# Three moves inside the eight-step attention round: score products of step 3, output products of step 6, and the split of the new keys

## The chip, the cores and the metric

One core of a Trainium2 chip runs the whole program, one launch. Its engines (TensorE or PE, VectorE or DVE, ScalarE or ACT, GpSimd or POOL, and SyncE or SP, which issues transfers) run their own instruction streams and meet only at semaphores. The metric is the device time of one execution in microseconds; the median of three is what is compared.

## The reference

The program is a stack of four layers on 64 sequences of 32 tokens by 512; the change touches only the attention of the fourth:

```python
q = rope(rmsnorm(x @ Wq.T))         # 32 query heads of 128
k = rope(rmsnorm(x @ Wk.T))         # 8 key heads, each shared by 4 query heads
v = x @ Wv.T
k_all = concat([k_cache[pages], k]) # 512 cached keys and 32 new ones
v_all = concat([v_cache[pages], v])
scores = (q @ k_all.T) * SCALE      # cached keys past the length are masked
probs  = softmax(scores)
o = (probs @ v_all) @ Wo.T
```

Around it stand a per-sequence matrix product, low-rank layers, a feed-forward layer and, last, a low-rank layer that adds into the result.

## The kernel before, in words

All matrix products are made of three float16 products: every factor is kept as a high and a low half (`mm3`, lines 96 to 100; its three matmuls appear in the profile as L98, L99 and L100). Hence every value that is to be a factor is first rounded by ScalarE into the high half, and VectorE then subtracts to get the low half.

The attention (lines 806 to 1422) runs 64 rounds: 4 groups of two key heads (`HP`) by 16 tiles of 128 tokens (`NT`). One round `n` works on four sequences with two key heads each, so it has 8 items, one for each step `j`. The running number of an item is `m = 8 n + j`. Each engine has a hand-written list of work for one step (the function `step` of each engine); the first and the last round are written out, and the 62 between are a loop. No scheduler rearranges anything: the order of the lines is the order of the engine.

The item that a step works on differs by operation, as the items are pipelined. In step `j` the engines do:

- PE (line 1395): `weigh(m-1)`, the product of probabilities and values for the item before (15 matmuls; the first waits for ScalarE's copy of the transposed probabilities, `pt_ev`); `score(m+2)`, queries by cached keys (3 matmuls); `turn_probs(m)`, 10 transposes of the probabilities; `turn_keys(m+3)`, 8 transposes of cached keys; then `write_out`, the output projection of the round before, in portions (2 heads in step 4, 1 in step 5, 2 in step 6, 3 in step 7), and a `slot`.
- ACT (line 1119): `exps(m+1)` (waits for the negative row maximum, `neg`), squares for the norm in steps 1 to 3, `o_evac(m-1)`, `prob_hi(m+1)` (waits for the reciprocal of the sum, `rec`), `pt_evac(m)` (lines 1108 and 1109), `kt_evac(m+3)` and a `slot`.
- DVE (line 1234): `sums(m+1)` (lines 1164 and 1166, ends with `rec`), `scores(m+2)` (line 1155 copies the scores of the new keys from SN to SS, line 1156 adds the mask and takes the maximum, line 1159 makes `neg`), `o_evac(m-1)` (line 1175), `prob_lo(m+1)` (line 1170, the low half of the probabilities), masks, and a `slot`.
- POOL (line 1012): the rotation of keys and queries (`rotate`, lines 978 to 992: an addition L985, a power L988, a product L992), and the gathers of cached keys and values (a mark L965 and an indirect DMA L966).

The slots prepare the next round's queries and new keys. PE's slot 0 to 2 project; slot 3 transposes the rotated new keys (TK); slots 4 and 5 transpose the two halves of the rotated queries (TQ); slot 6 multiplies queries by new keys (`KN,QT` in the profile, 24 matmuls) and waits for `qt_lo`, which VectorE gives when it has split the second half of the queries (L1218, after ScalarE's L1095). ScalarE's slot 3 rounds the new keys (L1092), VectorE's slot 3 subtracts (L1214, semaphore `kn_lo`). VectorE's `rope` (lines 1196 to 1198) does three rotations per round, in slots 0, 1 and 2; the third one belongs to the second half of the queries. Slots 0 to 2 of ACT and DVE run one step later than PE's. The first portion of `write_out` waits for `kn_lo`, because it writes the bank that held the new keys.

The lines that matter for the order of the work around the change:

```python
if j == 6 and not first:                # PE, lines 1399 to 1404
    write_out(n - 1, WO_HEADS[j])
if j == 6 and not last:
    slot(n, j, n + 1)
if not (last and j >= J - 2):
    score(m + 2, n if j < J - 2 else n + 1, (j + 2) % J)
```

Of the kernel before, what the change touches and what calls it, by code (L numbers as in the profile page):

```python
# [805 lines left out]
def attention(nc, a, dram, res, banks, halves, Y):  # L806
# [12 lines left out]
    J = 2 * BT  # L819
# [8 lines left out]
    with ExitStack() as ctx:  # L828
# [50 lines left out]
        with nc.Block() as block:  # L879
# [152 lines left out]
            WO_HEADS = {4: (0, 1), 5: (2,), 6: (3, 4), 7: (5, 6, 7)}  # L1032
# [112 lines left out]
            def _(dve):  # L1145
# [15 lines left out]
                def sums(m, j):  # L1161

                    dve.wait_ge(s["exp"], m + 1)
                    dve.tensor_scalar(st[:, j % 2, 3:4], st[:, j % 2, 2:3], 1.0 / PSC, None, ALU.mult).then_inc(s["sum"], 1)
                    dve.wait_ge(s["sum"], m + 1)
                    dve.reciprocal(st[:, j % 2, 4:5], st[:, j % 2, 3:4]).then_inc(s["rec"], 1)  # L1166

                def prob_lo(m, j):
                    dve.wait_ge(s["ph_hi"], m + 1)
                    dve.scalar_tensor_tensor(PH[:, j % 2, 1, :], SS[:, j % 2, :], st[:, j % 2, 4:5], PH[:, j % 2, 0, :],  # L1170
                                             ALU.mult, ALU.subtract).then_inc(s["prob"], 1)

                def o_evac(n, m, j):
                    dve.wait_ge(s["o_hi"], m + 1)
                    dve.scalar_tensor_tensor(outputs(n, 1, j), OB[j % 2][:, P:2 * P].rearrange("p (h t) -> p h t", h=HR), 1.0 / PSC,
                                             outputs(n, 0, j), ALU.mult, ALU.subtract).then_inc(s["o_lo"], 1)
# [57 lines left out]
                def step(n, j, first, last):  # L1234
                    m = n * J + j
                    if not (last and j == J - 1):
                        sums(m + 1, j + 1)
                    if j == 6 and not last:
                        slot(n, j, n + 1)
                    if not (last and j >= J - 2):  # L1240
                        scores(m + 2, (j + 2) % J, n + 1 if j < J - 2 else n + 2)
                    if not (first and j == 0):
                        o_evac(n if j > 0 else n - 1, m - 1, (j - 1) % J)
                    if not (last and j == J - 1):
                        prob_lo(m + 1, j + 1)
                    if not last:
                        if j == 0:
                            dve.wait_ge(s["mask_ok"], n * BT + BT)
                            lengths(n + 1)
                        for b in {0: (0,), 1: (1,), 7: (2, 3)}.get(j, ()):  # L1250
                            mask(n + 1, b)
                    if j in (1, 2, 3) and not last:
                        slot(n, j - 1, n + 1)
                    if j in (3, 4, 5) and not last:
                        slot(n, j, n + 1)
                    if j == 7 and not first:
                        y_add(n - 1)
# [5 lines left out]
                def mask(n, b):  # L1263

                    dve.wait_ge(s["lc_ok"], n + 1)
                    dve.tensor_scalar(MK[:, b, :], iota[:, :], lcol[:, b:b + 1], -BIG, ALU.is_ge, ALU.mult).then_inc(s["mask_ok"], 1)
# [18 lines left out]
            def _(pe):  # L1285
# [12 lines left out]
                def score(m, n, j):  # L1298
                    b, v = j // 2, j % 2
                    pe.wait_ge(s["kt_ev"], m + 1)  # L1300
                    if v == 0 or j == 1:
                        pe.wait_ge(s["qt_lo"], n * 2 + 1 + v)
                    if not (isinstance(m, int) and m < 2):
                        pe.wait_ge(s["ttr"], m - 1)
                    mm3(pe, SB[j % 2][:, :], lambda h: QT[:, h, j, :],
                        lambda h: KT[:, j % 2, h, :], True, True).then_inc(s["s_mm"], 1)
# [31 lines left out]
                def write_out(n, heads):  # L1338

                    if heads[0] == 0:  # L1340
                        pe.wait_ge(s["o_lo"], n * J + J)
                        pe.wait_ge(s["wo_in"], n // NT * (16 * len(WO_RANGE)) + 16 * len(WO_RANGE))

                        pe.wait_ge(s["kn_lo"], NR if isinstance(n, int) and n >= NR - 2 else n + 3)
                        pe.wait_ge(s["y_add"], n + 1)
                    for q in heads:
                        last = mm3(pe, PB[1][:, :], lambda h: OT[:, ds(n % 2, 1), h, q, :].rearrange("p o t -> p (o t)"),
                                   lambda h: wo[:, h, q, :], q == 0, q == QH - 1)
                    if heads[-1] == QH - 1:
                        last.then_inc(s["wo_mm"], 1)  # L1350

                def slot(n, j, nn):
                    first = isinstance(nn, int) and nn == 0
                    g = nn % NT

                    if j == 0:
                        pe.wait_ge(s["wkv_in"], nn // NT * (16 * len(WKV_RANGE)) + 16 * len(WKV_RANGE))
                        if not first:
                            pe.wait_ge(s["sn_ev"], nn)
                        project(nn, PB[0], wkv, 0, g).then_inc(s["kv_mm"], 1)  # L1360
                    if j == 1:
                        pe.wait_ge(s["wq_in"], nn // NT * (16 * len(WQ_RANGE)) + 16 * len(WQ_RANGE))
                        if not first:
                            pe.wait_ge(s["kn_lo"], nn)
                            if not isinstance(nn, int):
                                pe.wait_ge(s["y_add"], nn - 1)
                        project(nn, PB[1], wq, 0, g).then_inc(s["q_mm"], 1)
                    if j == 2:
                        pe.wait_ge(s["rope"], nn * 3 + 1)
                        pe.wait_ge(s["vh_lo"], nn + 1)  # L1370
                        project(nn, PB[0], wq, WQ, g).then_inc(s["q_mm"], 1)
                    if j == 3:
                        pe.wait_ge(s["roped"], nn * 3 + 1)
                        pe.wait_ge(s["rope"], nn * 3 + 2)
                        for h in range(2):
                            last = pe.transpose(PB[1][:, h * P:(h + 1) * P], TK[:, h * HD:(h + 1) * HD], res["identf"][:, :])
                        last.then_inc(s["kn_mm"], 1)
                    if j in (4, 5):
                        pe.wait_ge(s["roped"], nn * 3 + j - 2)
                        if j == 4:  # L1380
                            pe.wait_ge(s["rope"], nn * 3 + 3)
                        else:
                            pe.wait_ge(s["qt_lo"], nn * 2 + 1)
                        for h in range(HR):
                            last = pe.transpose(PB[0][:, h * P:(h + 1) * P], TQ[:, j - 4, h * HD:(h + 1) * HD], res["identf"][:, :])
                        last.then_inc(s["qt_mm"], 1)
                    if j == 6:
                        pe.wait_ge(s["qt_lo"], nn * 2 + 2)
                        for i in range(J):
                            b, v = i // 2, i % 2  # L1390
                            last = mm3(pe, PB[0][:, i * S:(i + 1) * S], lambda h: QT[:, h, i, :],
                                       lambda h: KN[:, h, v, S * b:S * b + S], True, True)
                        last.then_inc(s["sn_mm"], 1)

                def step(n, j, first, last):
                    m = n * J + j
                    if not (first and j == 0):
                        weigh(m - 1, n if j > 0 else n - 1, (j - 1) % J)
                    if j == 6 and not first:
                        write_out(n - 1, WO_HEADS[j])  # L1400
                    if j == 6 and not last:
                        slot(n, j, n + 1)
                    if not (last and j >= J - 2):
                        score(m + 2, n if j < J - 2 else n + 1, (j + 2) % J)
                    turn_probs(m, j)
                    if not (last and j >= J - 3):
                        turn_keys(m + 3, n if j < J - 3 else n + 1, (j + 3) % J)
                    if j in (4, 5, 7) and not first:
                        write_out(n - 1, WO_HEADS[j])
                    if j < 6 and not last:  # L1410
                        slot(n, j, n + 1)
# [280 lines left out]
```

## Time and profile before

| what | value |
|---|---|
| median of three executions | 3044.91 us (3041.35 to 3046.58) |
| the profiled execution's own time | 3042.99 us |
| its span, first to last instruction | 3041.2 us |
| mean granted TensorE clock | 0.966 of full speed |
| busy share PE, DVE, ACT, POOL | 90%, 72%, 69%, 38% |

The profile has a row for each group of like instructions in order of time: start in us from the start of the span, length in us, engine, line, operation, what it writes and reads, and the count. In brackets stands the idle time of the engine just before, and what ended it. A matmul row ends when its result has left the array, so a following matmul starts before that end. ScalarE and VectorE rows overlap a little in the same way. Register and semaphore instructions are not shown as work.

### The profile page before, as it was taken

Reading aid. Unit: us, or ns where it says so; the run is one execution under the profiler, and the core shown is the slowest. Engines: PE = TensorE matmul, PEld = TensorE weight load, DVE = VectorE, ACT = ScalarE, POOL = GpSimd, SP = SyncE. Lnnn points to the kernel's source line nnn. Section 1 sums busy time; section 2 is a strip of 40 time slices with the busy share of each in tenths; the row PEclk is TensorE's granted clock in tenths of the full one; section 3 lists DMA queues with packets and bytes.
Section 4 is the critical chain, followed back from the end, with each engine's and each line's share of the span. In section 5 each row is a group of like instructions: output and inputs, shape, how many; then the busy total and the mean of one; then the engine's idle time right before and its main releaser. Section 6 shows DMA issues by size and latency. Waiting matters only on the chain. (4 is left out here: it accounts for less than half of the span.)

```text
span 3041.2 us, 86515 instructions
## 1 busy us (share of the span) xinstructions
PE 2732.7 (90%) x27500; PEld 1822.3 (60%) x27500; DVE 2187.8 (72%) x6029; ACT 2085.4 (69%) x5577; POOL 1163.0 (38%) x1735
## 2 busy tenths in 40 slices
PE   1778778699999999899999998999999899999997
PEld 1344444366666666666666666666666666666663
DVE  5666666577777777677777776777777677777764
ACT  4545545377777777677777776777777677777772
POOL 4010110244444444344444444444444344444422
PEclk7899889799999999999999999999999999999999
DMA  4546545633333343333333433333334433333324
GB/s 176 187 144 212 169 156 170 226 116 114 114 119 122 117 161 119 130 126 114 119 123 114 155 122 131 116 114 126 116 114 155 141 114 114 121 121 120 121 86 135
DMA packets 116658, 408.20 MB, mean 134 GB/s; under 512 B 16338, under 2 KB 41234, under 8 KB 83090
## 3 DMA queue, kind: packets, MB, share of 16 engines
q0 software_dynamic: 38720, 273.17, 26.4%
q1 hardware_dynamic: 77906, 134.63, 13.4%
q8 instruction: 16, 0.26, 0.0%
q14 instruction: 16, 0.13, 0.0%
HBM read 352.17 MB, written 47.19 MB: 131 GB/s over the span
## 5 line engine op out<-in xcount | busy, mean ns | idle before, releaser
L1102 ACT ACTIVATE PH<-SS,st 128x544 f16<-128x544 f32 x512 | 382.6, 747 | 153.3 <-DVE st L1166 153.2
L1155 DVE COPY SS<-SN 128x32 f32<-128x32 f32 x512 | 183.9, 359 | 404.2 <-PE bank L100 383.2
L98 PE MATMUL bank<-PT,KV 128*128 128x128 f16 x2048 | 373.5, 221 | 82.9 <-ACT PT L1109 60.8
L1170 DVE SCALAR_TENSOR_TENSOR PH<-SS,st,PH 128x544 f16<-128x544 f32 x512 | 440.9, 861 | 1.2 <-ACT PH L1102 1.2
L1060 ACT ACTIVATE SS<-SS,st 128x544 f32<-128x544 f32 x512 | 390.1, 762 | 0.0
L1156 DVE CUSTOM_DVE_ANT_0 SS<-bank,MK,mnew 128x512 f32<-128x512 f32 x512 | 380.4, 743 | 0.0
L1316 PEld LDWEIGHTS bank<-ident,PH 128*128 128x128 f16 x4096 | 286.1, 98 | 147.4 <-issue 54.6
L1108 ACT ACTIVATE PT<-bank 128x512 f32<-128x512 f32 x512 | 302.9, 592 | 103.9 <-PE bank L1317 103.8
L99 PE MATMUL bank<-PT,KV 128*128 128x128 f16 x2048 | 371.5, 220 | 0.0
L100 PE MATMUL bank<-PT,KV 128*128 128x128 f16 x2048 | 371.5, 220 | 0.0
L1316 PE MATMUL bank<-ident,PH 128*128 128x128 f16 x4096 | 342.4, 220 | 6.4 <-DVE PH L1170 1.3
L1074 ACT ACTIVATE junk<-bank 128x128 f32<-128x128 f32 x640 | 177.3, 277 | 237.6 <-PE bank L100 221.9
L1295 PE MATMUL bank<-ident,KV 128*128 128x128 f16 x4096 | 315.2, 220 | 0.7 <-ACT KT L1056 0.7
L1056 ACT ACTIVATE KT<-bank 128x512 f32<-128x512 f32 x512 | 310.0, 606 | 6.7 <-PE bank L1295 6.4
L966 POOL DMA_INDIRECT KV<-kv_split,ic x256 | 266.5, 1041 | 112.5 <-issue 111.5
L965 POOL TENSOR_TENSOR mark<-power 128x1 f32<-128x1 f32 x256 | 74.7, 292 | 605.6 <-PE bank L100 595.4
L98 PE MATMUL bank<-W,x3T 128*128 128x512 f16 x768 | 294.2, 383 | 13.1 <-DMA W<-w_split 13.1
L99 PE MATMUL bank<-W,x3T 128*128 128x512 f16 x768 | 293.8, 383 | 0.0
L100 PE MATMUL bank<-W,x3T 128*128 128x512 f16 x768 | 293.6, 382 | 0.0
L98 PEld LDWEIGHTS bank<-PT,KV 128*128 128x128 f16 x2048 | 200.6, 98 | 146.9 <-ACT PT L1109 88.4
L1295 PEld LDWEIGHTS bank<-ident,KV 128*128 128x128 f16 x4096 | 252.8, 99 | 1.5 <-ACT KT L1056 1.0
L985 POOL TENSOR_TENSOR TK<-TK,T 128x256 f32<-128x256 f32 x64 | 46.4, 725 | 515.8 <-DVE T L1198 515.8
(279 smaller groups left out, 7631.5 us busy)
## 6 DMA issues: line engine op xcount, KB each, us to landing
bg_raw<-in_bulk SPq DMA_DIRECT2D x75, 512.0 KB, 4.2
w_split<-bg_split SPq DMA_DIRECT2D x80, 256.0 KB
W<-w_split SPq DMA_DIRECT2D x40, 512.0 KB, 5.5
kv_split<-bg_split SPq DMA_DIRECT2D x128, 128.0 KB
VN<-VH SPq DMA_DIRECT2D x256, 32.0 KB, 1.8
YT<-in_x SPq DMA_DIRECT2D x5, 1024.0 KB, 6.4
x_rows<-X SPq DMA_DIRECT2D x4, 1024.0 KB, 4.3
KV<-kv_split,ic POOLq DMA_INDIRECT x256, 5.8
```

Of the source, the lines that this page charges most:

```text
L98: pe.matmul(psum, left(0), right(0), start=first, stop=False, skip_group_check=True)
L99: pe.matmul(psum, left(0), right(1), start=False, stop=False, skip_group_check=True)
L100: return pe.matmul(psum, left(1), right(0), start=False, stop=last, skip_group_check=True)
L966: pool.indirect_dma_start(KV[:, b, :, :].rearrange("p c n -> p (c n)"), None, kv_rows, bass.IndirectOffsetOnAxis(ic[:, b:b + 1], 0)).then_ ...
L1056: act.activation(KT[:, j % 2, :, :].rearrange("p h k -> p (h k)").bitcast(F32), KTB[:, :], ACT.Copy).then_inc(s["kt_ev"], 1)
L1060: act.activation(SS[:, j % 2, :], SS[:, j % 2, :], ACT.Exp, bias=st[:, j % 2, 1:2], scale=SC, accum_out=st[:, j % 2, 2:3]).then_inc(s["exp ...
L1102: act.activation(PH[:, j % 2, 0, :], SS[:, j % 2, :], ACT.Copy, scale=st[:, j % 2, 4:5]).then_inc(s["ph_hi"], 1)
L1108: act.activation(PT[:, j % 2, :, 0:CL].bitcast(F32), PTB[:, :].rearrange("p (h k) -> p h k", h=2), ACT.Copy).then_inc(s["pt_ev"], 1)
L1156: dve.tensor_tensor_reduce(SS[:, j % 2, 0:CL], SB[j % 2][:, :], MK[:, j // 2, :], 1.0, mnew[:, j:j + 1], ALU.add, ALU.max, st[:, j % 2, 0: ...
L1170: dve.scalar_tensor_tensor(PH[:, j % 2, 1, :], SS[:, j % 2, :], st[:, j % 2, 4:5], PH[:, j % 2, 0, :], ALU.mult, ALU.subtract).then_inc(s[ ...
L1295: last = pe.transpose(halves[2][:, (h * CC + c) * P:(h * CC + c + 1) * P], KV[:, b, c, k0:k0 + HD], res["ident"][:, :])
L1316: pe.transpose(halves[3][:, (h * CC + c) * P:(h * CC + c + 1) * P], PH[:, j % 2, h, c * P:(c + 1) * P], res["ident"][:, :])
```

## The change

PE: in step 3 `score(m+2)` moves from ahead of `turn_probs` to behind `turn_keys`. In step 6 the portion of `write_out` moves from ahead of the products of slot 6 to behind `turn_keys`, where the other steps have it. DVE: in step 3 `scores(m+2)` moves from ahead of `o_evac` and `prob_lo` to behind them, and slot 3 (the low half of the new keys) moves ahead of slot 2's rotation. No instruction is added or removed.

```diff
@@ VectorE, step
-                    if not (last and j >= J - 2):
+                    if j != 3 and not (last and j >= J - 2):
                         scores(m + 2, (j + 2) % J, n + 1 if j < J - 2 else n + 2)
                     if not (first and j == 0):
                         o_evac(n if j > 0 else n - 1, m - 1, (j - 1) % J)
                     if not (last and j == J - 1):
                         prob_lo(m + 1, j + 1)
+                    if j == 3:
+                        scores(m + 2, j + 2, n + 1)
...
+                    if j == 3 and not last:
+                        slot(n, 3, n + 1)
                     if j in (1, 2, 3) and not last:
                         slot(n, j - 1, n + 1)
-                    if j in (3, 4, 5) and not last:
+                    if j in (4, 5) and not last:
                         slot(n, j, n + 1)
@@ TensorE, step
-                    if j == 6 and not first:
-                        write_out(n - 1, WO_HEADS[j])
                     if j == 6 and not last:
                         slot(n, j, n + 1)
-                    if not (last and j >= J - 2):
+                    if j != 3 and not (last and j >= J - 2):
                         score(m + 2, n if j < J - 2 else n + 1, (j + 2) % J)
                     turn_probs(m, j)
                     if not (last and j >= J - 3):
                         turn_keys(m + 3, n if j < J - 3 else n + 1, (j + 3) % J)
-                    if j in (4, 5, 7) and not first:
+                    if j == 3:
+                        score(m + 2, n, j + 2)
+                    if j in WO_HEADS and not first:
                         write_out(n - 1, WO_HEADS[j])
```

## Rows read from the trace of the kernel before

**Rows 1.** The page: busy time of the engines over the span.

```profile
PE 2732.7 (90%) x27500; PEld 1822.3 (60%) x27500; DVE 2187.8 (72%) x6029; ACT 2085.4 (69%) x5577; POOL 1163.0 (38%) x1735
```

**Rows 2.** What TensorE waited for, 640 to 2930 us: total, times, longest.

```profile
PE bank L98 <- ACT PT L1109: 55.1, 124, 0.5
```

**Rows 3.** Timeline of TensorE, steps 3 to 7 of one round.

```profile
1505.76 0.61 PE L1295 MATMUL bank<-ident,KV 128*128 128x128 f16 x8
1506.20 0.39 PE L1376 MATMUL bank<-identf,TK 128*128 128x128 f32 x2
1507.07 0.23 PE L98 MATMUL bank<-PT,KV 128*128 128x128 f16 x1 [0.48 <-ACT PT L1109]
...
1509.94 0.39 PE L98 MATMUL bank<-W,OT 128*128 128x512 f16 x1 [0.21 <-issue]
...
1511.68 0.22 PE L98 MATMUL bank<-PT,KV 128*128 128x128 f16 x1
...
1513.42 0.38 PE L1316 MATMUL bank<-ident,PH 128*128 128x128 f16 x4
...
1515.53 0.23 PE L98 MATMUL bank<-PT,KV 128*128 128x128 f16 x1
...
1517.67 0.18 PE L98 MATMUL bank<-KN,QT 128*128 128x32 f16 x1
...
1519.48 0.61 PE L1295 MATMUL bank<-ident,KV 128*128 128x128 f16 x8
1520.50 0.23 PE L98 MATMUL bank<-PT,KV 128*128 128x128 f16 x1 [0.41 <-ACT PT L1109]
```

**Rows 4.** Timeline of ScalarE, steps 3 and 4 of the same round.

```profile
1503.99 0.28 ACT L1074 ACTIVATE junk<-bank 128x128 f32<-128x128 f32 x1 [0.77 <-PE bank L100]
...
1505.61 0.75 ACT L1102 ACTIVATE PH<-SS,st 128x544 f16<-128x544 f32 x1
...
1506.73 0.29 ACT L1109 ACTIVATE PT<-bank 128x128 f32<-128x128 f32 x1
...
1507.62 0.79 ACT L1060 ACTIVATE SS<-SS,st 128x544 f32<-128x544 f32 x1
...
1509.98 0.75 ACT L1102 ACTIVATE PH<-SS,st 128x544 f16<-128x544 f32 x1 [1.32 <-DVE st L1166]
```

**Rows 5.** Timeline of VectorE, steps 2 to 4 of the same round.

```profile
1501.57 0.78 DVE L1170 SCALAR_TENSOR_TENSOR PH<-SS,st,PH 128x544 f16<-128x544 f32 x1
...
1505.40 0.18 DVE L1155 COPY SS<-SN 128x32 f32<-128x32 f32 x1 [1.53 <-PE bank L100]
...
1506.28 0.15 DVE L1159 TENSOR_SCALAR st<-st 128x1 f32<-128x1 f32 x1
...
1506.64 1.46 DVE L1170 SCALAR_TENSOR_TENSOR PH<-SS,st,PH 128x544 f16<-128x544 f32 x1
...
1508.95 0.41 DVE L1198 TENSOR_TENSOR T<-bank,tab 128x256 f32<-128x256 f32 x1
1509.28 0.41 DVE L1214 TENSOR_TENSOR KN<-bank,KN 128x256 f16<-128x256 f32 x1
...
1509.78 0.16 DVE L1166 RECIPROCAL st<-st 128x1 f32<-128x1 f32 x1
1509.98 1.36 DVE L1155 COPY SS<-SN 128x32 f32<-128x32 f32 x1
```

**Rows 6.** Timeline of GpSimd, steps 2 to 4 of the same round.

```profile
1501.61 0.78 POOL L965 TENSOR_TENSOR mark<-power 128x1 f32<-128x1 f32 x1 [0.16 <-POOL ic L955]
...
1506.47 1.04 POOL L992 TENSOR_TENSOR TQ<-TQ,rstd 128x512 f32<-128x512 f32 x1
...
1510.01 1.28 POOL L985 TENSOR_TENSOR TQ<-TQ,T 128x512 f32<-128x512 f32 x1
```

**Rows 7.** Timeline of TensorE, step 6 of the first round (no output products there).

```profile
632.19 0.23 PE L98 MATMUL bank<-PT,KV 128*128 128x128 f16 x1 [0.49 <-ACT PT L1109]
...
633.89 0.19 PE L98 MATMUL bank<-KN,QT 128*128 128x32 f16 x1 [0.69 <-DVE QT L1218]
```

## The prediction, made before the changed kernel was run

> **What bounds the kernel now.** I read the page first: TensorE is busy for 90% of the span, VectorE and ScalarE for some 70%, GpSimd for 38% [rows 1]. So a round can shorten only where TensorE waits, and the second view is the list of its waits: 124 times, twice in each of the 62 looped rounds, it waits for ScalarE's copy of the transposed probabilities, 55.1 us in all [rows 2]. The third is TensorE's timeline of one round, to see where these waits stand; the fourth the other engines' timelines, to see who is late there. The rounds repeat this pattern, so one stands for all. Below, times are us after 1500.
>
> A matmul row ends later than the engine is free: eight key transposes last 0.61 us by their row, but the next operation starts 0.44 after them, 5.76 to 6.20 [rows 3]. So each idle time in brackets is 0.16 to 0.17 longer in truth, and I reckon from start to start. TensorE then waits in four places: before weigh(3), at 7.07; before the first output products, at 9.94, by 0.21 + 0.16 = 0.37; briefly before the probability transposes of step 5, at 13.42; and before weigh(6), where it was free at 19.48 + 0.44 = 19.92 and started at 20.50, by 0.58 [rows 3].
>
> **The change, part by part.** All moved instructions exist before, at their known prices; what counts is who waits.
>
> *Score products of step 3 (TensorE).* Three matmuls pass the 18 transposes, and all lie before weigh(3). That wait ends with ScalarE's second copy, at 6.73 + 0.29 = 7.02; ScalarE has worked without a pause since 3.99, when the query projection released its squares [rows 4]. It reaches the copy only after squares, output rounding and prob_hi(4); transposes that are ready 0.65 earlier don't help it. So weigh(3) stays at 7.07: gain 0. The scores themselves come 1.0 later, which costs nothing on TensorE; what they cost on VectorE follows.
>
> *VectorE in step 3.* Before, it copied the new scores at 5.40, as soon as TensorE had them, and gave the row maximum (neg) at 6.28 + 0.15 = 6.43, in time that it otherwise spends waiting for ScalarE [rows 5]. Now it first waits for prob_hi(4), which ends at 5.61 + 0.75 = 6.36 [rows 4]. prob_lo(4) then starts at 6.39. It lasts 0.78 in step 2, but 1.46 in step 3, where GpSimd's product runs from 6.47 to 7.51 [rows 5, 6]: the two engines keep each other out, and in step 2 it is GpSimd's mark that stretches to 0.78 [rows 6]. The copy of scores(5), right behind prob_lo, has the same weakness: in step 4 it lasts 1.36 in place of 0.18, until 0.05 after GpSimd's addition ends [rows 5, 6]. So either prob_lo goes first, to 7.17, GpSimd's held product (1.04 long) runs until about 8.1, and the copy ends at 8.15; or GpSimd goes first, prob_lo ends at 8.10 as before and the copy at 8.20. From the copy's end to neg takes 6.43 - 5.58 = 0.85. So neg(5) comes at 9.00 or 9.05, in place of 6.43. I take 9.00: prob_lo leads by 0.08 here, and in step 2 it won with 0.04 [rows 5, 6].
>
> The Trainium skill (SBUF — State Buffer, section Who interferes with whom) says that VectorE with two SBUF inputs, or in a two-port mode, and a reading GpSimd lock one port pair, and the one that starts first has it for its whole instruction. By that rule neg(5) is at 9.00 and the sum 3110; the copy of step 4, however, started 0.03 ahead of GpSimd by its row and lost, and if the row's habit holds for prob_lo as well it is 9.05 and 3113.
>
> Behind neg on VectorE stand the new keys' split (0.41) and rotation three. The split ends at 9.41 in place of 9.28 + 0.41 = 9.69. The output products started 0.25 after it, so they start at 9.66, a gain of 0.28. But the rotation ends 1.26 after the split (as 9.36 after 8.10), at 10.67; rec(5) another 0.25 later (9.94 after 9.69), at 10.92, in place of 9.94 [rows 5]. ScalarE's exps(5), which started at 7.62, now waits for neg until 9.03; with 0.79 and a short read it is done by 9.9, before VectorE needs it. Queued behind it on ScalarE are the output rounding, prob_hi(5) and the copy for weigh(4). prob_hi(5) waited for rec even before, by 1.32 [rows 4], so all the delay goes through: it starts at 10.96, and the copy ends 1.41 later (7.02 after 5.61), at 12.37. weigh(4) starts at 12.42 in place of 11.68. TensorE was ready at 9.66 + (11.68 - 9.94) = 11.40, so a wait of 1.02 stands where none was.
>
> *Step 5.* The copy of scores(6) follows rec(5), at 10.95. GpSimd's addition of the third rotation (1.28 long) is released by the rotation's end at 10.67, so it is ahead again: the copy ends at about 12.15 in place of 11.34, 0.80 later, and prob_lo(5) and the transposes at 13.42 with it: 14.22. From weigh(4) to them took 1.74 at most before (13.42 - 11.68), so TensorE is there by 14.16 and waits again. All later chains of step 5 move by the same 0.80, weigh(5) to 16.33. Steps 3 to 5 cost **0.80** a round. Bounds: if only the copy of step 4 escaped GpSimd, 0.45; if prob_lo lost, 0.90; if the copy of step 3 got ahead of GpSimd, neg(5) at 8.12 and rec(5) at 10.05, nothing.
>
> *Output products of step 6.* Six matmuls move from before the new-key products (KN) to behind the key transposes. There they cover the wait before weigh(6) fully: 0.58 gained. But they now cover nothing ahead of KN, which needs the split of the second query half. The first round has no output products and shows the bare price: KN starts 1.70 after weigh(5), 632.19 to 633.89, with a wait on L1218 of 0.69 + 0.16 = 0.85 [rows 7]. In the looped round weigh(5) at 15.53 had just been released by ScalarE too, so the same ScalarE and VectorE pieces follow and the same 1.70 holds. Step 6 was 20.50 - 15.53 = 4.97. Now it is 1.70, plus KN to weigh(6) without its wait, 20.50 - 17.67 - 0.58 = 2.25, plus the output products, 17.67 - 15.53 - 0.85 = 1.29: 5.24. Cost **0.27**. Queued behind KN's wait are score(8), both transposes and the output products. Bounds: a gain of 0.58 if KN's wait vanished, a loss of 0.35 if VectorE's later queue made it slightly longer.
>
> No transfer is issued in the moved steps; GpSimd's gathers and SP's copies only move with the round.
>
> **Sum.** 63 rounds have step 3's slots, 62 both parts: 63 x 0.80 + 62 x 0.27 = 50 + 17 = 67. The profiled execution took 2 us less than the median of the runs shown, 3042.99 against 3044.91; against its own time the sum is **3110**.
>
> **Rivals.**
> 1. *The copy of step 3 gets ahead of GpSimd* (VectorE's pieces follow each other without a gap, and GpSimd's held product may lose twice). Then steps 3 to 5 cost nothing and step 6 alone 17: 3060. Against it: a held GpSimd instruction asks earlier than the copy does.
> 2. *The cover works* (faster). The place is KN in step 6: if the query split came by the time weigh(5) is through, 0.85 after its start, no wait is left there, 0.58 is saved, and with 0.28 at the output products of step 4 the round is 0.86 shorter, if the later neg(5) also costs nothing: 62 x 0.86 = 53, or 2990. For it stand the 124 waits that the moves aim at; against it the 1.70 of the first round.
> 3. *It cancels*: the copy of step 3 gets ahead and KN's wait is shorter by the 0.27: within 6 us of before.
> 4. *The delay grows*: the shifted GpSimd work holds one more copy, by an estimated third of the 1.18 that the copy of step 4 lost: 63 x 0.4 more, 3135.
>
> **How the numbers follow.** No change means within 0.2%, about what a measurement of this kernel can tell. The forecast, with its bounds (0.45 gives 3088, 0.90 gives 3117), has 0.70; rival 1 has 0.13, rival 2 0.07, rival 3 0.04, rival 4 0.06. The predicted time is the forecast's, 3110. The range reaches down to rival 1 and a little beyond, 3054, and up to 3124; it leaves out rivals 2, 3 and 4, 0.17. Faster 0.07, same 0.04, slower 0.89. The forecast's own range is 3085 to 3120.
>
> **What would show it.** In TensorE's timeline: weigh(3) still waits 0.48 behind ScalarE; weigh(4) waits about 0.85 by its bracket, for ScalarE, which waits for VectorE's reciprocal; KN waits about 0.7 behind L1218; weigh(6) waits no more; the output products of step 4 start earlier after weigh(3), by 0.28. On VectorE the copy of step 3 lasts near 1.0 or prob_lo still 1.46. A round takes 1.07 longer. The forecast is wrong if weigh(4) starts without a wait, if KN follows weigh(5) at once, or if weigh(3) moves.

## The result and the profile after

The changed kernel is slower: 3099.91 us in the median of five executions against 3042.44 in five of the kernel before, ratio 1.0191 (95% interval 1.0177 to 1.0206). The profiled execution took 3098.77 us (span 3097.0), 56 more than the one before. The page of the profile shows the same work in a longer span: TensorE is busy for as long as in [rows 1], on a smaller share.

```profile
span 3097.0 us, 86453 instructions
...
PE 2730.8 (88%) x27500; PEld 1824.9 (59%) x27500; DVE 2188.5 (71%) x6029; ACT 2089.1 (67%) x5577; POOL 1187.4 (38%) x1735
```

So the time went into waits of TensorE. This is the list of them (total, times, longest), the counterpart of [rows 2]:

```profile
PE bank L98 <- ACT PT L1109: 82.0, 124, 0.8
PE bank L98 <- DVE QT L1218: 42.5, 62, 0.7
PE bank L98 <- DMA VN<-VH: 23.0, 3, 8.2
...
PE bank L1389 <- POOL TQ L992: 0.4, 1, 0.4
```

In the kernel before, the same list also has these lines:

```profile
PE bank L98 <- DMA VN<-VH: 22.1, 3, 7.9
PE bank L98 <- issue: 13.1, 61, 0.3
PE bank L1385 <- POOL TQ L992: 2.2, 1, 2.2
```

ScalarE's copy is still waited for twice a round, and the total grew from 55.1 to 82.0 us. A new line stands under it, once a round: the split of the second query half. The waits for transfers (DMA) are as before, and the short wait at the output products, 13.1 us in all, is gone. Added up, 82.0 + 42.5 - 55.1 - 13.1 = 56.3 us, which is about the loss of the profiled execution. TensorE's timeline of one round places these waits; it answers to [rows 3]. Line numbers behind VectorE's step function are 4 higher than before (L1316 is now L1320).

```profile
1528.58 0.23 PE L98 MATMUL bank<-PT,KV 128*128 128x128 f16 x1 [0.48 <-ACT PT L1109]
...
1531.08 0.38 PE L98 MATMUL bank<-W,OT 128*128 128x512 f16 x1
...
1533.82 0.23 PE L98 MATMUL bank<-PT,KV 128*128 128x128 f16 x1 [0.84 <-ACT PT L1109]
...
1535.62 0.38 PE L1320 MATMUL bank<-ident,PH 128*128 128x128 f16 x4
...
1537.72 0.23 PE L98 MATMUL bank<-PT,KV 128*128 128x128 f16 x1
...
1539.42 0.19 PE L98 MATMUL bank<-KN,QT 128*128 128x32 f16 x1 [0.69 <-DVE QT L1218]
...
1542.98 0.22 PE L98 MATMUL bank<-PT,KV 128*128 128x128 f16 x1
```

All times in this paragraph are counted from weigh(3) of their own kernel, at 1507.07 before and 1528.58 after. The output products of step 4 follow 2.50 behind it in place of 2.87: their wait is gone. weigh(4) follows 5.24 behind in place of 4.61, with a bracket of 0.84 where none stood. The transposes of step 5 follow at 7.04 in place of 6.35. Step 6, from weigh(5) to weigh(6), takes 5.26 in place of 4.97: the wait at its end has gone, and one of 0.69 (0.85 from start to start) stands in its middle. A round, start to start, takes 37.43 us in place of 36.47.

Who made weigh(4) late shows in the other engines' timelines of these steps. ScalarE:

```profile
1530.52 0.75 ACT L1060 ACTIVATE SS<-SS,st 128x544 f32<-128x544 f32 x1 [1.23 <-DVE st L1159]
...
1532.37 0.75 ACT L1102 ACTIVATE PH<-SS,st 128x544 f16<-128x544 f32 x1 [0.85 <-DVE st L1166]
```

VectorE, the counterpart of [rows 5]:

```profile
1527.91 0.78 DVE L1170 SCALAR_TENSOR_TENSOR PH<-SS,st,PH 128x544 f16<-128x544 f32 x1 [0.20 <-ACT PH L1102]
1528.61 1.02 DVE L1155 COPY SS<-SN 128x32 f32<-128x32 f32 x1
...
1530.33 0.15 DVE L1159 TENSOR_SCALAR st<-st 128x1 f32<-128x1 f32 x1
1530.40 0.42 DVE L1214 TENSOR_TENSOR KN<-bank,KN 128x256 f16<-128x256 f32 x1
...
1531.66 0.41 DVE L1198 TENSOR_TENSOR T<-bank,tab 128x256 f32<-128x256 f32 x1
...
1532.17 0.17 DVE L1166 RECIPROCAL st<-st 128x1 f32<-128x1 f32 x1
1532.36 1.18 DVE L1155 COPY SS<-SN 128x32 f32<-128x32 f32 x1
```

GpSimd, the counterpart of [rows 6]:

```profile
1527.99 1.60 POOL L992 TENSOR_TENSOR TQ<-TQ,rstd 128x512 f32<-128x512 f32 x1
...
1532.24 1.26 POOL L985 TENSOR_TENSOR TQ<-TQ,T 128x512 f32<-128x512 f32 x1 [0.75 <-DVE T L1198]
```

The low half of the probabilities got ahead of GpSimd's product by 0.08 and kept its 0.78; the product stretched from 1.04 to 1.60, and the copy of scores(5) waited for it until 1529.63. Everything on VectorE behind that copy is late. ScalarE's exponential waits 1.23 for the row maximum. The reciprocal (L1166) ends 3.76 after weigh(3) in place of 2.87, ScalarE's prob_hi(5) waits 0.85 for it, and weigh(4) waits for what follows prob_hi(5). The copy of step 4 is held too, as it was before, until GpSimd's addition ends at 1533.50.

### The profile page after: what moved, and what is told of

Its sections match the earlier page's. It is cut to its first block and busy times, and to the rows that moved or that the text cites. A ratio compares the mean times of both kernels' runs of the same rounds, so it can differ in the third digit from the quotient of the medians.

```text
span 3097.0 us, 86453 instructions
## 1 busy us (share of the span) xinstructions
PE 2730.8 (88%) x27500; PEld 1824.9 (59%) x27500; DVE 2188.5 (71%) x6029; ACT 2089.1 (67%) x5577; POOL 1187.4 (38%) x1735
## 3 DMA queue, kind: packets, MB, share of 16 engines
q1 hardware_dynamic: 77906, 134.63, 13.1%
## 5 line engine op out<-in xcount | busy, mean ns | idle before, releaser
L1155 DVE COPY SS<-SN 128x32 f32<-128x32 f32 x512 | 223.2, 436 | 344.6 <-PE bank L100 323.6
L1170 DVE SCALAR_TENSOR_TENSOR PH<-SS,st,PH 128x544 f16<-128x544 f32 x512 | 403.5, 788 | 14.6 <-ACT PH L1102 14.6
L1320 PEld LDWEIGHTS bank<-ident,PH 128*128 128x128 f16 x4096 | 287.7, 98 | 132.4 <-issue 40.5
L1320 PE MATMUL bank<-ident,PH 128*128 128x128 f16 x4096 | 342.9, 220 | 11.4 <-DVE PH L1170 2.7
L965 POOL TENSOR_TENSOR mark<-power 128x1 f32<-128x1 f32 x256 | 66.5, 260 | 586.7 <-PE bank L100 576.4
L1175 DVE SCALAR_TENSOR_TENSOR OT<-bank,OT 128x128 f32 (+1 forms) x512 | 149.2, 291 | 146.1 <-ACT OT L1116 128.9
```

The source lines that it names most:

```text
L1320: pe.transpose(halves[3][:, (h * CC + c) * P:(h * CC + c + 1) * P], PH[:, j % 2, h, c * P:(c + 1) * P], res["ident"][:, :])
```

## The experiments

The theory at the start was that the loss has two places: step 6, where the products that moved now leave KN uncovered, and VectorE's list in steps 3 and 4, where the copies meet GpSimd. Its rivals were that all of the loss comes from one place, or that it comes from the length of VectorE's serial list, with GpSimd beside it by chance.

**One part alone: step 6.**

```diff
-                    if j == 6 and not first:
-                        write_out(n - 1, WO_HEADS[j])
...
-                    if j in (4, 5, 7) and not first:
+                    if j in WO_HEADS and not first:
                         write_out(n - 1, WO_HEADS[j])
```

> Only the move of step 6's output products is kept; all else is as before. Theory (the products uncover the wait of the new-key products for the query split): weigh(6) no longer waits, 0.58 us gained a round, and the new-key products start 1.70 us after weigh(5) with a bracket near 0.69 behind L1218, so a round takes 36.47 + 0.27 = 36.74 us and the run is 62 x 0.27 = 17 us slower than before. Rival (the move covers the wait and costs nothing): 62 x 0.58 = 36 us faster. Second rival (the whole loss of the change comes from VectorE): 0.

Measured 3059.64 us against 3043.55, ratio 1.0053 (1.0041 to 1.0065), 16 us slower; a round takes 36.74 us. The products cover 0.58 and uncover 0.85.

**One part alone: VectorE's list.**

```diff
-                    if not (last and j >= J - 2):
+                    if j != 3 and not (last and j >= J - 2):
                         scores(m + 2, (j + 2) % J, n + 1 if j < J - 2 else n + 2)
...
                         prob_lo(m + 1, j + 1)
+                    if j == 3:
+                        scores(m + 2, j + 2, n + 1)
...
+                    if j == 3 and not last:
+                        slot(n, 3, n + 1)
```

(Slot 3 is taken out of the line below, as in the change.)

> Only VectorE's list is changed (scores of step 3 behind the low half of the probabilities, new keys ahead of the third rotation); TensorE's list is as before. Theory (ScalarE bounds weigh(3), so the place of the score products on TensorE is worth nothing, and VectorE's serial order with GpSimd's product in it makes the loss): weigh(3) waits as before, neg of item 5 comes 2.5 us later than before, weigh(4) waits 0.84 by its bracket, weigh(6) waits 0.41, and a round takes 36.47 + 0.68 = 37.15 us: 63 x 0.68 = 43 us slower. Rival (the score products' move is part of the loss, or part of a gain): clearly different from 43 us, and with e1 it doesn't add up to the 56 us of the whole change.

Measured 3088.10 us, ratio 1.0147 (1.0132 to 1.0161), 44.5 us slower; a round takes 37.18 us. The two parts, 16 and 44.5, add up to 60.5, against the 57.5 of the whole change. The difference is within what the intervals allow, so TensorE's place for the score products is worth nothing that these runs can tell.

**One part alone: the new keys first.** Only slot 3 goes ahead of slot 2 in VectorE's list.

```diff
+                    if j == 3 and not last:
+                        slot(n, 3, n + 1)
                     if j in (1, 2, 3) and not last:
                         slot(n, j - 1, n + 1)
-                    if j in (3, 4, 5) and not last:
+                    if j in (4, 5) and not last:
                         slot(n, j, n + 1)
```

> Only VectorE's split of the new keys goes ahead of the third rotation; the scores stay where they were. Theory (the next bound stands right behind): the wait of 0.37 us at the output products of step 4 goes, but weigh(4) then waits about 0.13 for ScalarE, and the probability transposes of step 5 still start when the copy of scores(6), held by GpSimd, lets them, so that they take over the rest: a round stays at 36.47 us, within 3 us of before in all. Rival (the wait is a gain): 63 x 0.37 = 23 us faster.

Measured 3042.70 us, ratio 0.9997 (0.9988 to 1.0006): nothing. The timeline shows that the wait moved and isn't gone. The first output product has no bracket, and a new bracket stands at the transposes of step 5.

```profile
1510.88 0.23 PE L98 MATMUL bank<-PT,KV 128*128 128x128 f16 x1 [0.48 <-ACT PT L1109]
...
1513.38 0.38 PE L98 MATMUL bank<-W,OT 128*128 128x512 f16 x1
...
1517.24 0.38 PE L1318 MATMUL bank<-ident,PH 128*128 128x128 f16 x4 [0.30 <-DVE PH L1170]
...
1524.31 0.23 PE L98 MATMUL bank<-PT,KV 128*128 128x128 f16 x1 [0.41 <-ACT PT L1109]
```

**One part alone: the score products on TensorE.**

```diff
-                    if not (last and j >= J - 2):
+                    if j != 3 and not (last and j >= J - 2):
                         score(m + 2, n if j < J - 2 else n + 1, (j + 2) % J)
...
+                    if j == 3:
+                        score(m + 2, n, j + 2)
```

> Only TensorE's score products of step 3 move behind the key transposes; VectorE keeps its old order. Theory: weigh(3) waits as before, as ScalarE bounds it; VectorE's copy of scores(5) starts 1.0 us later, at the same time as GpSimd's product. If GpSimd holds it, neg of item 5, the low half, the rotation and the reciprocal all come about 1.3 us later and a round takes up to 37.7 us; if the copy gets ahead, about 0.3 later, 36.8 us. So 20 to 80 us slower. Rival (the move gains TensorE's wait before weigh(3)): 63 x 0.65 = 41 us faster.

One execution took 3047.75 us beside a median of 3045.32; a round takes 36.51 us, 0.04 more than before. The rival fell, as weigh(3) waits as before; but the expected loss of at least 20 us didn't come either. VectorE's timeline:

```profile
1509.38 0.18 DVE L1155 COPY SS<-SN 128x32 f32<-128x32 f32 x1 [2.54 <-PE bank L100]
...
1510.62 0.78 DVE L1170 SCALAR_TENSOR_TENSOR PH<-SS,st,PH 128x544 f16<-128x544 f32 x1
...
1513.28 1.03 DVE L1155 COPY SS<-SN 128x32 f32<-128x32 f32 x1
```

The copy got ahead of GpSimd's product (1509.38 against 1509.45 in GpSimd's timeline), and the low half came after the product's end, so neither was held. VectorE's list was some 0.3 late at the copy of step 4; but that copy ends with GpSimd's addition either way, and it took 1.03 in place of 1.36. The hold that costs time in the kernel before absorbed the delay.

**Keep GpSimd's product out of the way.** The changed kernel, with one wait more.

```diff
+                    if i == 1 and not (isinstance(n, int) and n == 0):
+                        pool.wait_ge(s["pv_mm"], n * J - J + 4)
                     pool.tensor_tensor(th, th, rstd[:, h0:h0 + nh].unsqueeze(2).to_broadcast([P, nh, HD]), ALU.mult).then_inc(s["roped"], 1)
```

> The changed kernel, with one wait more on GpSimd: its product of the second rotation starts only once weigh(3) is done, so that it doesn't run beside VectorE's low half of the probabilities and the copy of scores(5). Nothing is left out. Theory (VectorE's loss in step 3 is the time in which GpSimd's product holds it): the low half keeps 0.78 us, the copy falls from 1.02 to 0.18 us, neg of item 5 comes 0.85 us earlier than in the changed kernel, the wait of 0.84 at weigh(4) falls to about 0.1, and what is left of the loss is the 0.27 of step 6 plus what GpSimd's later third rotation costs: 5 to 25 us slower than before in place of 56. Rival (the loss is the length of VectorE's serial list, GpSimd only happens to run beside it): neg stays where it is, and the run stays near 56 us slower.

Measured 3099.77 us, ratio 1.0182 (1.0167 to 1.0196): as slow as the changed kernel, as the rival said, but not for the rival's reason. VectorE (its line numbers are two higher here; neg is L1161):

```profile
1530.06 0.78 DVE L1172 SCALAR_TENSOR_TENSOR PH<-SS,st,PH 128x544 f16<-128x544 f32 x1 [0.20 <-ACT PH L1104]
1530.76 0.17 DVE L1157 COPY SS<-SN 128x32 f32<-128x32 f32 x1
...
1531.63 0.15 DVE L1161 TENSOR_SCALAR st<-st 128x1 f32<-128x1 f32 x1
...
1533.67 1.94 DVE L1157 COPY SS<-SN 128x32 f32<-128x32 f32 x1
```

GpSimd:

```profile
1531.83 1.04 POOL L994 TENSOR_TENSOR TQ<-TQ,rstd 128x512 f32<-128x512 f32 x1 [1.83 <-PE bank L100]
...
1533.19 1.06 POOL L966 DMA_INDIRECT KV<-kv_split,ic  x1 [0.16 <-issue]
1534.28 1.28 POOL L985 TENSOR_TENSOR TQ<-TQ,T 128x512 f32<-128x512 f32 x1
```

In step 3 all came as expected: the copy is down to 0.17, and neg ends 1.05 behind weigh(3) (1530.73) in place of 1.90. weigh(4) waits 0.16 in place of 1.00, start to start. But the delayed product pushed GpSimd's gather and addition back, and the copy of step 4 started inside the gather's row: it ended with the addition behind the gather and took 1.94, and the transposes of step 5 then waited 0.90 by their bracket. The wait had moved again. This run shows the hold in step 3, and can't price it; for that the copy itself had to be made immune.

**Make the copy immune.** A maximum over an axis of one element gives the same numbers as the copy.

```diff
-                    dve.tensor_copy(SS[:, j % 2, CL:CL + S], SN[:, j, :]).then_inc(s["sn_cp"], 1)
+                    dve.tensor_reduce(SS[:, j % 2, CL:CL + S], SN[:, j, :].unsqueeze(2), AX.X, ALU.max).then_inc(s["sn_cp"], 1)
```

In the changed kernel:

> The changed kernel; VectorE's copy of the new scores (SN to SS, 128x32, line 1155) is made as a maximum over an axis of one element, the same numbers by a reduction. Theory (the copy itself is what GpSimd keeps out; a reduction of one operand doesn't share a port with it): it stays near 0.2 us in every step, neg of item 5 comes about 0.85 us earlier than in the changed kernel, weigh(4) waits near 0.1, the transposes of step 5 don't wait, and a round takes 36.47 - 0.46 + 0.27 = 36.28 us: 12 us faster than before, with the change's order. Rival (the serial list on VectorE is what costs, or a reduction is held as well): a round stays at 37.4 us, 56 us slower.

Measured 3029.29 us against 3045.32, ratio 0.9941 (0.9927 to 0.9954), 16 us faster than the kernel before, with the change's whole order in place; a round takes 36.20 us. The view of what touches SN (least, median, longest in ns) for the changed kernel:

```profile
L1155 DVE COPY SS<-SN x512: 168/181/1189, 597.8 to 3008.1; 128x32 f32<-128x32 f32 x171
```

and for this one:

```profile
L1155 DVE TENSOR_REDUCE SS<-SN x512: 172/186/189, 600.8 to 2936.0; 128x32 f32<-128x32 f32 x171
```

Of 512 copies none is held any more, where the changed kernel had held ones in steps 3 and 4 of each round and in step 5 of most. That settles it against the serial list: the list is as long as in the changed kernel, and VectorE does it in the same order.

In the kernel before:

> The kernel before, with the same reduction in place of the copy; nothing else. Theory: the copy of step 4 falls from 1.36 to about 0.2 us, the transposes of step 5 lose their wait of 0.25 us, while the wait of 0.37 at the output products of step 4 and those before weigh(3) and weigh(6) stay: 63 x 0.25 = 16 us faster than before. Rival (the copy of step 4 is not on the path): no difference.

Measured 3026.80 us, ratio 0.9936 (0.9922 to 0.9949), 18.5 us faster; the low half of step 3 is still held, for 1.45. With the reduction in both kernels the change costs 3029.29 - 3026.80 = 2.5 us, in place of 57.5, and a round takes the same 36.2 us in both. Step 6 still costs 0.23 a round there, and weigh(4) follows weigh(3) 0.22 sooner, which makes up for it.

**Cover both waits of step 6.** The kernel before with the heads dealt out otherwise.

```diff
-            WO_HEADS = {4: (0, 1), 5: (2,), 6: (3, 4), 7: (5, 6, 7)}
+            WO_HEADS = {4: (0, 1), 5: (2,), 6: (5,), 7: (6, 7)}
...
                     if j == 6 and not first:
-                        write_out(n - 1, WO_HEADS[j])
+                        write_out(n - 1, (3, 4))
...
-                    if j in (4, 5, 7) and not first:
+                    if j in WO_HEADS and not first:
                         write_out(n - 1, WO_HEADS[j])
```

> The kernel before, with the output products dealt out otherwise: step 6 keeps heads 3 and 4 ahead of the new-key products and takes head 5 behind the key transposes; step 7 has heads 6 and 7 left. Theory (step 6 has two waits, one ahead of the new-key products and one ahead of weigh(6), and each needs its own cover): the new-key products start as before, one head of 0.65 us covers the 0.58 before weigh(6), and step 7 becomes 0.65 shorter without a wait of its own: a round takes 36.47 - 0.58 = 35.89 us, 62 x 0.58 = 36 us faster than before. Rival (a wait comes back in step 7 or in the next round): less than 10 us faster.

Measured 3006.86 us, ratio 0.9871 (0.9856 to 0.9886), 38 us faster; a round takes 35.88 us, and no wait came back.

**Together.** The three edits e10, e6 and e4 on the kernel before:

> The kernel before with three things: the copy of the new scores as a reduction (e10), the output products dealt out as in e6, and VectorE's split of the new keys ahead of the third rotation (e4, worth nothing alone). Theory (each wait has its own cause, and e4's gain was only hidden by the held copy): of TensorE's 1.85 us of waits a round only 0.65 before weigh(3), bound by ScalarE, and some 0.13 before weigh(4) are left, a round takes 34.62 + 0.78 = 35.40 us, 62 x 1.07 = 66 us faster than before. If e4's part stays worthless, 36 + 16 = 52 us faster.

Measured 2976.23 us against 3044.39, ratio 0.9773 (0.9759 to 0.9786), 68 us faster, and the fastest version here. Now the new keys' early split earns something. The gains of e10 and e6 add up to 57 us, and weigh(4) follows weigh(3) after 4.38 us, where e10 alone has 4.62. So the split is worth 0.24 a round, some 11 to 15 us, of the 0.37 that it takes away at the output products; the other 0.13 is now a wait before weigh(4), too short for a bracket. No run has e10 and e6 without the split, so this is worked out from sums and timelines. TensorE's waits, as a list:

```profile
PE bank L98 <- ACT PT L1109: 30.4, 64, 0.5
PE bank L98 <- DMA VN<-VH: 22.9, 3, 8.0
PE bank L1387 <- POOL TQ L992: 2.1, 1, 2.1
```

One wait a round is left in the list, before weigh(3), where ScalarE is the bound. The same two repairs in the changed kernel:

> The changed kernel with the reduction and with heads 3 and 4 back ahead of the new-key products, head 5 behind the key transposes. Theory (the two places where the change lost time are the held copy and the uncovered new-key products, and nothing else): waits of 0.65 before weigh(3) and 0.16 before weigh(4) are left, a round takes 34.62 + 0.81 = 35.43 us, 62 x 1.04 = 64 us faster than before, the same as e11 within 5 us. Rival (VectorE's longer serial list still costs where nothing is held): over 10 us slower than e11.

Measured 2979.38 us, ratio 0.9786 (0.9773 to 0.9800), 65 us faster: the intervals of the two overlap, and a round takes 35.40 us against 35.38. With both repairs the change's other moves gain or lose nothing that these runs can tell.

## Why the prediction held, point by point

- **Score products of step 3: gain 0.** Held. weigh(3) waits 0.48 behind ScalarE in both profiles, and moving the products alone left a round at 36.51.
- **neg(5) at 9.00.** It ended at 1530.48. weigh(3) starts at 1528.58 here and at 1507.07 in the profile before; with these 21.51 taken off, the prediction's scale, neg ended at 8.97. The rule of the Trainium skill (SBUF — State Buffer, section Who interferes with whom) that the first to start has the port for its whole instruction agrees here by the rows: prob_lo led by 0.08, kept its 0.78, and the copy behind it found GpSimd's held product ahead. For the copy of step 4, which started 0.03 ahead by its row and was held [rows 5, 6], the rows don't bear the rule out; the last section comes back to it.
- **Output products of step 4: gain 0.28.** It was 0.37, the whole wait. And it is no gain of the round: in the run of that part alone the transposes of step 5 took it back.
- **Steps 3 to 5: cost 0.80.** The mechanism was right, and this term was too large: 0.69 at the transposes of step 5 (7.04 less 6.35). The step that failed is the sum along VectorE's list: I let the split of the keys start when neg had ended, 9.00 to 9.41, but it starts 0.08 earlier, while neg's row still runs, and neg itself was 0.03 early, so the split ended at 9.31. The 0.10 went through the rotation (10.56 for 10.67), the reciprocal (10.83 for 10.92) and GpSimd's addition to the copy of step 4 (12.03 for 12.15).
- **Step 6: cost 0.27.** It was 0.29 in the changed kernel, 0.27 in the run of that part alone. The first round of the kernel before had shown KN's bare wait of 0.85, and the looped rounds now show the same.
- **Sum and range.** 0.69 + 0.29 = 0.98 foreseen by measured terms, 0.96 in the round; 62 rounds of it are 60 us; the loss was 56 in the profiled executions and 57.5 in the medians, and the forecast said 67. Of the 11 us between 67 and 56 the term of steps 3 to 5 makes 7. Of the rest, 2.6 is in two rounds (1588.5 to 1665.2 in the profile before) that run over a usual round by 3.8 us before and by 1.2 in this kernel; a single wait of TensorE for GpSimd's rotated queries (L992) stands there, 2.2 us before and 0.4 now. The forecast had no term for that. The forecast's range held the time. (Its upper bound, 0.90 a round, gives 3116 by its own terms and not 3117, which moves nothing.)
- **The rivals.** The copy of step 3 didn't get ahead, so rival 1 fell. The cover of step 6 works on the wait that it aims at and opens another, so rival 2 fell by its own point: KN starts 1.70 behind weigh(5), not 0.85. Nothing cancelled, so rival 3 fell. Rival 4 asked for one more held copy, and there is none beyond those that the forecast counts: the copy of step 5 is held for 0.49 (1536.24 to 1536.73), but it was held for 0.49 in the kernel before too (1514.04 to 1514.53).

What stays open: the parts add up to 60.5 us and the whole is 57.5. By the rounds the parts are 0.28 and 0.71, 0.99 together against 0.96, which is 2 of the 3 us; the intervals are too wide to say more. The move of VectorE's scores without the early split of the new keys wasn't run; that the scores alone make VectorE's part of the loss rests on the timelines and on the split being worth nothing alone. And the last wait, before weigh(3), wasn't tried.

## What to carry to other kernels

Moving work behind a wait covers that wait and uncovers what the work stood in front of; look up the start-to-start distance that the uncovered pair needs (here the first round shows it, as it lacks the moved work) before counting the gain. An edit that is worth nothing alone can gain once the next bound is gone (here about two thirds of its wait), so repairs of one chain are to be judged together. Where a short copy in SBUF is held by another engine, look for a form of it that isn't: here a reduction gave the same numbers, and none of 512 was held.

## What the runs showed of the hardware that was not expected

- The engines of this kernel meet not only at semaphores: a copy of 128x32 floats in SBUF on VectorE, 0.18 us alone, is held by GpSimd's additions and products, for up to 1.38 us in the kernel before. GpSimd's power (L988, 128x4) held none: in the kernel before, 122 copies ran beside it in 0.18 to 0.20 us.
- In the run with the extra wait, the copy of step 4 starts inside the row of GpSimd's indirect gather in 62 rounds (1533.67, in 1533.19 to 1534.25) and takes 1.94 to 2.05 us, until the addition behind the gather ends (1535.61 against 1535.56). The gather by itself isn't what holds it. In the kernel before, two copies at the end of the attention start inside a gather's row, with no addition for microseconds after it, and take 0.18 us. One of them, from VectorE's and GpSimd's timelines:

```profile
2936.30 0.18 DVE L1155 COPY SS<-SN 128x32 f32<-128x32 f32 x1 [0.47 <-PE bank L100]
...
2935.95 0.95 POOL L966 DMA_INDIRECT KV<-kv_split,ic  x1 [0.15 <-issue]
```

So it looks as if an addition that is ready behind a gather shuts the copy out before its own row starts; this is argued from these rows, and no run was made to test it.

- The same numbers by a reduction took 172 to 189 ns in all 512 cases, beside the same GpSimd work. The Trainium skill (SBUF — State Buffer, section Who interferes with whom) says that a reduction on this chip never contends; these 512 rows agree.
- The one whose row starts first doesn't always win. Copies that led the addition behind a gather were held, by 0.03 in [rows 5, 6] and by 0.61 in the run with the extra wait. Leads of 0.04 (low half against a mark, [rows 5, 6]), 0.07 (copy against product, e3) and 0.08 (low half against product, the changed kernel) won; none of these GpSimd instructions stood behind a gather. By the start times of the rows, then, being first isn't enough where a gather stands ahead of the addition.
